# Graph attention layer in float32 on one core: an eight-bank PSUM ring, a reordered neighbour sum, a size test by transpose, and a rearranged last batch

### What does this kernel compute?

```python
Wh = jnp.matmul(h, W)                                   # (32, 512, 1024) x (1024, 1024)
Wh = Wh.reshape(B, N, H, F).transpose(0, 2, 1, 3)
Wh1 = jnp.matmul(Wh, a[:, :, :F, :])
Wh2 = jnp.matmul(Wh, a[:, :, F:, :])
e = jax.nn.leaky_relu(Wh1 + Wh2, negative_slope=ALPHA)
mask = (adj == 0)[:, None, :, :]
att = jnp.where(mask, NEG_INF, e)
att = jax.nn.softmax(att, axis=-1)
att = att * adj_weight[:, None, :, :]                   # adj_weight is adj
h_prime = jnp.matmul(att, Wh)
h_prime = h_prime.transpose(0, 2, 1, 3).reshape(B, N, H * F)
return jax.nn.elu(h_prime)
...
x = _layernorm(x + _L0_gnn_ref(x, adj, adj, L0_gnn_W, L0_gnn_a), axis=-1)
```

### Which lines change?

Five things are done. The tile units gets all eight banks, the transposes of the wide run sharing the upper four of them; in run 0 both kinds of unit go round all eight, so a sum unit waits for the score of the Wh unit in its bank, and a Wh unit for the sum unit of the batch before. In run 0 the sum units come in the order (0,0), (1,0), (0,1), (1,1), (2,0), ... as (t, c). The reduction of the size over the partitions is no longer a GpSimd partition_all_reduce: VectorE copies it over 128 columns, TensorE transposes that into a bank, VectorE takes the maximum and sets the flag. In the last batch row tiles 2 and 3 of the ELU have their own space (x_joined and adj_int, no longer in use) in place of the two slots of p_sb, GpSimd adds the residual for tiles 0 and 1 and VectorE for 2 and 3, and VectorE's order of that work is another. The tiles size to wide_flag, 44 bytes of a partition in all, move from ahead of adjT to behind ident, and zero, eps and minus_half further back.

```diff
         adjT_b = sb("adjT_b", [P, 2, T, P], BF16)
-        size = sb("size", [P, T], F32)
-        size_max = sb("size_max", [P, T], F32)
-        size_top = sb("size_top", [P, 1], F32)
-        size_all = sb("size_all", [P, 1], F32)
-        wide_flag = sb("wide_flag", [P, 1], I32)
         adjT = sb("adjT", [P, T, T, P], F32R)
...
         ident = sb("ident", [P, P], F32)
-        zero = sb("zero", [P, 1], F32)
-        eps = sb("eps", [P, 1], F32)
-        minus_half = sb("minus_half", [P, 1], F32)
+        size = sb("size", [P, T], F32)
+        size_max = sb("size_max", [P, T], F32)
+        size_top = sb("size_top", [P, 1], F32)
+        size_all = sb("size_all", [P, 1], F32)
+        wide_flag = sb("wide_flag", [P, 1], I32)
         e_row = sb("e_row", [P, T, H], F32)
...
-        units = ps("units", [P, R, BANK], F32)
-        xT_ps = ps("xT_ps", [P, C, KC * P], F32)
-        adjT_ps = ps("adjT_ps", [P, 2, T * P], F32)
+        units = ps("units", [P, U, BANK], F32)
+        xT_ps = units[:, R:R + C, :]
+        adjT_ps = units[:, R + C:R + 2 * C, :]
...
+        def ring(run):
+            return U if run == 0 else R
+        def agg_order(run):
+            if run == 0:
+                return [(0, 0), (1, 0), (0, 1), (1, 1), (2, 0), (2, 1), (3, 0), (3, 1)]
+            return [(t, c) for t in range(T) for c in range(C)]
+        def agg_place(run, t, c):
+            return agg_order(run).index((t, c))
+        def last_p(t):
+            if t == 2:
+                return x_joined[:, :, :].rearrange("p k i -> p (k i)")
+            return adj_int[:, :, :].rearrange("p s n -> p (s n)").bitcast(F32)
...
                 batches(pool, batch, run)
-                if run == 0:
-                    pool.wait_ge(size_top_done, 1)
-                    pool.partition_all_reduce(size_all[:, :], size_top[:, :], P, bass.bass_isa.ReduceOp.max
-                                              ).then_inc(size_all_done, 1)
-                    pool.wait_ge(size_all_done, 1)
-                    pool.tensor_scalar(wide_flag[:, :], size_all[:, :], WIDE, None, ALU.is_ge).then_inc(wide_done, 1)
...
                 residual(q_last, 1, 1)
-                norm_factors(q_last, 1, 0)
-                residual(q_last, 1, 2)
-                for t in range(1, T):
+                for t in range(T):
                     norm_factors(q_last, 1, t)
...
-                pool.nop().then_inc(res_done, 1)
+                pool.nop().then_inc(res_done, T - 2)
                 whole(run)
...
                 u = C * t + c
-                bank = units[:, u % R, :]
-                if u >= R:
+                bank = units[:, u % ring(run), :]
+                if u >= ring(run):
...
-                    pe.wait_ge(v_done, 16 * q + 8 * s - R + u + 1)
+                    pe.wait_ge(v_done, 16 * q + 8 * s - ring(run) + u + 1)
                 for k in range(K):
...
             def agg_unit(q, s, t, c, run):
-                a_unit = C * t + c
-                bank = units[:, a_unit % R, :]
-                if a_unit < R:
-                    pe.wait_ge(prod_done, 16 * q + 8 * s + R + a_unit + 1)
+                place = agg_place(run, t, c)
+                bank = units[:, place % ring(run), :]
+                if place < ring(run):
+                    pe.wait_ge(prod_done, 16 * q + 8 * s + U - ring(run) + place + 1)
                 else:
-                    pe.wait_ge(v_done, 16 * q + 8 * s + a_unit - R + 1)
+                    pe.wait_ge(v_done, 16 * q + 8 * s + place - R + 1)
...
                     turn_x(qn, sn, 0, 1)
-                for t in range(T):
-                    for c in range(C):
-                        agg_unit(q, s, t, c, run)
+                for place, (t, c) in enumerate(agg_order(run)):
+                    if run == 0 and not more and place == R:
+                        turn_sizes(q, s)
+                    agg_unit(q, s, t, c, run)
+            def turn_sizes(q, s):
+                pe.wait_ge(size_spread, 1)
+                pe.wait_ge(v_done, 16 * q + 8 * s + 1)
+                pe.transpose(units[:, 0, 0:P], prod[:, 0:P], ident[:, :]).then_inc(size_turned, 1)
...
-            def split_wh(q, s, t, c):
+            def split_wh(q, s, t, c, run):
                 u = C * t + c
                 act.wait_ge(wh_summed, 16 * q + 8 * s + u + 1)
-                act.activation(wh_hi[:, t, cols(c)], units[:, u % R, :], ACT.Identity).then_inc(wh_hi_done, 1)
-            def exp_v(q, s, t, before):
-                n = 8 * q + 4 * s + t
-                act.wait_ge(v_done, 16 * q + 8 * s + 2 * t + 2)
+                act.activation(wh_hi[:, t, cols(c)], units[:, u % ring(run), :], ACT.Identity
+                               ).then_inc(wh_hi_done, 1)
+            def exp_v(q, s, t, before, run):
+                n = 8 * q + 4 * s + t
+                act.wait_ge(v_done, 16 * q + 8 * s + agg_place(run, t, 1) + 1)
                 if before > 1 or t > 1:
...
+            def last_exp_v(q, s, t, run):
+                n = 8 * q + 4 * s + t
+                p = last_p(t)
+                act.wait_ge(v_done, 16 * q + 8 * s + agg_place(run, t, 1) + 1)
+                act.activation(p, v_sb[:, t, :], ACT.Relu, scale=-1.0).then_inc(below_done, 1)
+                act.wait_ge(below_done, n + 1)
+                act.activation(p, p, ACT.Exp, scale=-1.0).then_inc(exp_done, 1)
...
                 batches(act, batch, run)
-                for t in range(1, T):
-                    exp_v(q_last, 1, t, 2)
+                exp_v(q_last, 1, 1, 2, run)
+                for t in range(2, T):
+                    last_exp_v(q_last, 1, t, run)
                 for t in range(T):
...
-            def split_wh(q, s, t, c, before):
+            def split_wh(q, s, t, c, before, run):
                 u = C * t + c
...
                 dve.wait_ge(wh_hi_done, n_u + 1)
-                dve.tensor_tensor(wh_lo[:, t, cols(c)], units[:, u % R, :], wh_hi[:, t, cols(c)].bitcast(F32),
+                dve.tensor_tensor(wh_lo[:, t, cols(c)], units[:, u % ring(run), :], wh_hi[:, t, cols(c)].bitcast(F32),
                                   ALU.subtract).then_inc(wh_lo_done, 1)
...
                 dve.tensor_tensor(prod[:, :].rearrange("p (h f) -> p h f", f=F),
-                                  units[:, u % R, :].rearrange("p (h f) -> p h f", f=F),
+                                  units[:, u % ring(run), :].rearrange("p (h f) -> p h f", f=F),
                                   a_sum[:, HC * c:HC * (c + 1), :], ALU.mult).then_inc(prod_done, 1)
...
-            def scale(q, s, t, c, before):
-                a_unit = C * t + c
-                dve.wait_ge(agg_summed, 16 * q + 8 * s + a_unit + 1)
-                if a_unit == 0:
+            def scale(q, s, place, before, run):
+                t, c = agg_order(run)[place]
+                dve.wait_ge(agg_summed, 16 * q + 8 * s + place + 1)
+                if place == 0:
                     dve.wait_ge(coef_done, 2 * q + s + 1)
...
                 dve.tensor_tensor(v_sb[:, t, cols(c)].rearrange("p (h f) -> p h f", f=F),
-                                  units[:, a_unit % R, :].rearrange("p (h f) -> p h f", f=F),
+                                  units[:, place % ring(run), :].rearrange("p (h f) -> p h f", f=F),
                                   coef[:, t, HC * c:HC * (c + 1)].unsqueeze(2).to_broadcast([P, HC, F]),
...
                         row_bounds(q, s)
-                    split_wh(q, s, t, 1, before)
+                    split_wh(q, s, t, 1, before, run)
                     if before > 0 and t < T - 1:
...
                 coefs(q, s, before)
-                scale(q, s, 0, 0, before)
-                scale(q, s, 0, 1, before)
+                for place in range(3):
+                    scale(q, s, place, before, run)
                 if run == 0:
...
-                        dve.wait_ge(size_max_done, B)
-                        dve.tensor_reduce(size_top[:, :], size_max[:, :], AX.X, ALU.max
-                                          ).then_inc(size_top_done, 1)
+                        spread_sizes()
                 if before > 0:
...
                     wait_for_stats(qp, 1 - s, T - 1, before)
-                scale(q, s, 1, 0, before)
+                scale(q, s, 3, before, run)
                 if before > 0:
                     row_stats(T - 1)
-                scale(q, s, 1, 1, before)
+                if more and run == 1:
+                    qn, sn = (q, 1) if s == 0 else (q + 1, 0)
+                    split_x(qn, sn, 0, True)
+                scale(q, s, 4, before, run)
+                scale(q, s, 5, before, run)
                 if not more:
                     elu(q, s, 0)
-                elif run == 1:
-                    qn, sn = (q, 1) if s == 0 else (q + 1, 0)
-                    split_x(qn, sn, 0, True)
-                scale(q, s, 2, 0, before)
-                scale(q, s, 2, 1, before)
+                scale(q, s, 6, before, run)
                 if not more:
```

(48 more changed lines are left out.)

### What did one profiled run look like?

How to read it: one execution, slowest core, us unless ns; L and a number is a source line. 1 busy time by engine, 2 the same in 40 slices (tenths; PEclk the granted TensorE clock), 3 DMA queues, 4 the chain that set the end, 5 groups by cost and what they waited for, 6 DMA issues and landing times.

```text
span 1972.2 us, 27306 instructions
## 1 busy us (share of the span) xinstructions
PE 1895.2 (96%) x8208; PEld 1538.2 (78%) x8208; DVE 1616.3 (82%) x2799; ACT 1173.0 (59%) x1583; POOL 646.1 (33%) x650
## 2 busy tenths in 40 slices
PE   8999999999999999999999999999999999999993
PEld 7877787777877778877778877778777788777782
DVE  6878887888888888878888888888888888888875
ACT  6555665566655566655666655666655666555653
POOL 0232332333333233333334333333332343333343
PEclk9999999999999999999999999999999999999996
DMA  7454544445444545444454445454444554445531
GB/s 222 112 123 141 140 120 120 120 141 138 130 124 122 140 134 138 130 120 120 141 138 132 131 122 134 141 138 120 130 119 134 141 137 127 120 130 141 139 97 55
DMA packets 389488, 256.28 MB, mean 130 GB/s; under 512 B 338128, under 2 KB 338128, under 8 KB 389328
## 3 DMA queue, kind: packets, MB, share of 16 engines
q1 hardware_dynamic: 389456, 255.91, 47.0%
HBM read 105.91 MB, written 67.11 MB: 88 GB/s over the span
## 4 chain that ended last, share of the span: by engine, by line
PE 35%; DVE 21%; DMA 11%; issue 11%; POOL 10%; ACT 8%; SPq 3%; DVEq 1%; ACTq 0%; POOLq 0%
PE units L445 20%; PE units L469 15%; DMA turning<-turning 9%; ACT turning L527 5%; POOL rstd L355 4%; DVE xT_lo L665 4%; DVE wh_lo L688 3%; DVE prod L693 3%; POOL var_eps L352 3%; ACT wh_hi L575 2%; DMA x_sb<-in_x 2%; DVE seen L711 2%; SPq L245 2%; DVE stats L815 2%; POOL shift L361 1%
## 5 line engine op out<-in xcount | busy, mean ns | idle before, releaser
L445 PE MATMUL units<-w_hi,xT_hi 128*128 128x512 f32 x2048 | 798.3, 390 | 2.1 <-DVE w_lo L909 2.1
L445 PE MATMUL units<-w_hi,xT_lo 128*128 128x512 f32 x2048 | 798.2, 390 | 0.0
L445 PE MATMUL units<-w_lo,xT_hi 128*128 128x512 f32 x2048 | 798.2, 390 | 0.0
L445 PEld LDWEIGHTS units<-w_hi,xT_hi 128*128 128x128 f32 x2048 | 385.1, 188 | 82.8 <-DVE xT_lo L665 2.5
L445 PEld LDWEIGHTS units<-w_hi,xT_lo 128*128 128x128 f32 x2048 | 385.0, 188 | 80.7
L445 PEld LDWEIGHTS units<-w_lo,xT_hi 128*128 128x128 f32 x2048 | 385.1, 188 | 80.4
L469 PE MATMUL units<-wh_hi,adjT 128*128 128x512 f32 x1024 | 411.7, 402 | 36.7 <-DVE v_sb L796 20.9
L345 POOL TENSOR_TENSOR x_sb<-p_sb,x_sb 128x1024 f32<-128x1024 f32 x127 | 329.7, 2596 | 311.0 <-DVE p_sb L805 310.6
L469 PE MATMUL units<-wh_lo,adjT 128*128 128x512 f32 x1024 | 405.3, 396 | 0.0
L352 POOL TENSOR_TENSOR var_eps<-mean_var,eps 128x1 f32<-128x1 f32 x128 | 83.3, 650 | 962.8 <-DVE mean_var L826 962.8
L665 DVE TENSOR_TENSOR xT_lo<-x_joined,xT_hi 128x512 fp32r<-128x512 f32 x252 | 303.0, 1245 | 0.4
(11 more groups left out here) (55 smaller groups left out, 1366.4 us busy)
## 6 DMA issues: line engine op xcount, KB each, us to landing
x_sb<-in_x SPq DMA_DIRECT2D x128, 512.0 KB, 3.4
out<-x_sb SPq DMA_DIRECT2D x128, 512.0 KB, 2.6
adj_int<-in_adj SPq DMA_DIRECT2D x128, 256.0 KB, 2.8
v_sb<-in_W SPq DMA_DIRECT2D x8, 256.0 KB, 6.5
x_sb<-in_W SPq DMA_DIRECT2D x8, 256.0 KB, 7.1
adjT_b<-adj_b SPq DMA_TRANSPOSE x128, 2.5
turning<-turning SPq DMA_TRANSPOSE x126, 4.5
p_sb<-in_a SPq DMA_DIRECT2D x1, 1024.0 KB, 10.3
```

Of the source, the lines that this page charges most:

```text
L445: mm = pe.matmul(bank, xs[:, t % 2, k, :], ws[:, k, cols(c)], start=(k == 0 and i == 0), stop=(k == K - 1 and i == 2))
```

### How long did it take before?

| what | before |
|---|---|
| time, median of 3 | 1976.11 us (1975.05 to 1978.82) |
| span of the profiled execution | 1972.2 us |
| PE (matmul) busy | 1895.2 us, 96% |
| DVE busy | 1616.3 us, 82% |
| ACT busy | 1173.0 us, 59% |
| POOL busy | 646.1 us, 33% |
| granted TensorE clock, stretch 60 to 1860 us | 1.00 |
| PE busy in the stretch 60 to 960 us | 880.33 us of 900.00 |
| PE busy from 1948 us to the end | 0.00 us |
| DMA | 256.28 MB, mean 130 GB/s |

### Did it help?

Change in run time: -3.8%.

The changed kernel takes 1899.47 us (median of 4, 1898.75 to 1899.64) against 1975.58 us (4 executions of the kernel before beside it). The ratio is 0.9617, with a 95% interval of 0.9606 to 0.9628: faster by 76 us. The forecast was 1911 us in a range of 1901 to 1927, so the direction was right and the gain was larger than the range allowed.

A forecast was written before the change was run, and what follows sets the result against it. The prediction took TensorE to bound the kernel and summed 1976 - 43 (waits) - 11 (end of last batch) = 1922 us without the address gain, 1910 with it; it forecast 1911 us, range 1901 to 1927.

The forecast's parts named there:

- step 2: Neighbour sum: eight banks and (1,0) second would remove nearly all of 43 us of waits, VectorE keeping up at 82%.
- Step 1: TensorE's waits in the neighbour sum: 20.9 + 15.8 = 36.7 us idle plus 6 us of slower first matmuls.
- the forecast's own way: Pricing waits in the neighbour sum as idle time plus 0.11 us for each slow restart.
- Step 3: Neighbour sum: moving adjT off its odd address could give 6 ns on 2048 matmuls, 12 us, a little better than even.
- Step 4: End of the last batch: VectorE's statistics would end near 1951.5 instead of 1962.27, 11 us less.
- The rival: TensorE's clock held back to 0.96 once gaps go: 77 us more, 1987 us; chance of slower 0.02.

### Why the gain was larger than forecast

**The main cause of the 76 us** is that TensorE, which bounds the kernel, no longer waits in the neighbour sum. In nearly every batch it had waited there twice: at the 15th matmul for the low part of the last Wh unit, and at the 33rd for a PSUM bank that VectorE frees only once the batch's coefficients exist. These waits, 54.2 us in all by the starts of the matmuls, became 4.2 us, so 50.0 of the 74.5 us between the two profiled spans are theirs. Another 13.7 us came from the address of the stationary operand, and 9.8 us from the end of the last batch. Undoing one part at a time in the changed kernel: with four banks instead of eight it took 1963.14 us (64 more), with the sum's units in their natural order 1925.58 (26 more), with adjT moved by 32 bytes 1914.12 (15 more), and with the reduction over partitions back on GpSimd 1908.77 (9 more), all against 1899.47. These add up to more than 76 because the banks and the order are not independent (step 2).

**Step 1, what the waits cost: wrong in size, and this is the step that failed.** The forecast took the 36.7 us of idle time that the page shows, plus 6 us for slower first matmuls, 43 us. The starts of the matmuls say 54.2 us, of which 50.0 went. The missing part is overlap: a matmul's record is 0.39 us long (its end is modelled by the profile) and the next one normally starts 0.23 us after it, so each wait begins 0.16 us before the record of the last matmul ends, and that stretch is not idle on the page. Some 60 waits of 0.16 us are 10 us; about 1 us more is matmuls at half clock, which the starts count too. The Trainium skill, "TensorE: Matmul & The Clock Gate", section "Step-by-step: what each phase is for", describes this: the last column still has to propagate through the array, and that drain is hidden under the next matmul. The rows agree that there is an overlap, 0.39 against 0.23 us. The changed kernel with the natural order again tested the ways of counting: its idle time rose by 17.2 us, by the forecast's own way with the slow restarts that makes about 20.5, its loss by starts rose by 24.0, and its time by 26. With the 10 us added, the sum of the forecast would have been near 1900, just below its range.

The other terms nearly cancelled: the address gave 2 us more than its term, the end of the last batch 1 less, the transpose of the sizes, which the forecast put at nothing, cost 1.3 us, and 2.3 us were in no term. The single value of 1911 us also took the address in full, though the forecast gave it little more than an even chance; without it the forecast would have been 1922.

**Step 2, that eight banks and the new order would remove nearly all of the waits: right.** In the changed kernel the sum of a batch runs on past the point where it had waited for the coefficients:

```profile
1051.96 0.39 PE L483 MATMUL units<-wh_lo,adjT 128*128 128x512 f32 x1
1052.18 0.39 PE L483 MATMUL units<-wh_hi,adjT 128*128 128x512 f32 x1
1052.18 0.23 DVE L809 TENSOR_TENSOR z_sum<-z_part 128x64 f32<-128x64 f32 x1
...
1053.03 0.22 DVE L818 TENSOR_TENSOR coef<-powers,z_sum 128x64 f32<-128x64 f32 x1
```

The 33rd matmul of that sum starts at 1052.18 us, 0.22 us after the 32nd and 0.85 us before the coefficients are even formed. VectorE kept up, at 85% of the span. One wait of the sum is left, 2.2 us of idle time in the third batch.

What the forecast did not see is that the two waits were one loss. The mean time from one batch to the next, by the start of each batch's sum, in one execution each (the kernel before with adjT moved by 32 bytes, the changed kernel, and the changed kernel with four banks or with the natural order):

| | natural order | new order |
|---|---|---|
| four banks | 60.06 us (adjT moved) | 60.14 us |
| eight banks | 58.98 us | 58.16 us |

With four banks the order is worth nothing: the bank is freed when the coefficients exist, and the 33rd matmul comes 9.0 us (natural order) and 9.1 us (new order) after the sum begins on the mean of the batches, so whatever is saved ahead of that point is waited away at it. With eight it is worth 0.8 us in each batch. Had only one of the two been made, the forecast's way of adding them would have been wrong.

**Step 3, that the address could give 12 us, a little better than even: it did, 13.7 us, in part by luck.** The distance between starts in the sum fell from 0.2334 to 0.2267 us, the distance in Wh, and moving adjT by 32 or by 64 bytes in the changed kernel, with no other operand of these matmuls moved, brought back 0.2332 us and 15 us each time. The forecast spoke of an odd address; that the change put adjT on a multiple of 128 bytes, and not on an odd multiple of 64, which costs as much as an odd multiple of 32, followed from nothing in its reasoning. In the kernel before, moving adjT by 32 bytes was worth only 6.6 us: the waits took part of it, growing from 54.2 to 57.6 us, and the spacing fell only to 0.2292. The Trainium skill, "SBUF — State Buffer", section "Operand start alignment", asks that an operand start at a multiple of its element size, and says that this is about legality and not speed. Every address here is such a multiple, and the pace still differed, 0.2332 against 0.2267 us.

**Step 4, the end of the last batch, 11 us: nearly right, 9.8 us.** GpSimd's reduction held the residuals back for 13.5 us (1934.62 to 1948.17 in the kernel before), and with it given back VectorE again waited 9.74 us for GpSimd. From the last coefficients to VectorE's last statistics the reduction alone accounts for 8.3 of 8.9 us; the rearrangement adds 0.6 with the reduction on GpSimd, and what it adds without it was not tried. The forecast's 11 us of VectorE's work were counted wrongly and came out right: it named three pairs of ELU and residual besides four statistics, which at 1.2 us for a step and 1.4 for a tile's statistics would be 13 us, while the trace has two pairs, and the stretch from 1876.24 to 1888.00 us lasted 11.8. The Trainium skill, "GPSIMD Engine Reference", section "Instruction dispatch", says that the first call of a freshly loaded kernel costs about 6 us without an instruction in the profile. The idle time before the reduction, put down to issue, was 5.69 us in the kernel before and 5.72 us with the reduction given back, which fits it; no run separates it further.

**The rival, a clock held back when the gaps are gone, did not come.** The mean granted clock was 1.00 from 60 to 1850 us, with TensorE busy 840.00 of 840.00 us in the stretch from 960 to 1800. It was at half (0.50, 1.2 GHz) once in either kernel, for 3.4 us: from 177.4 us before and from 175.1 us after, in both cases around the end of a wait of over 2 us in the third batch's sum, and it cost 1.1 to 1.6 us.

### What carries over to other kernels?

Where TensorE is the bound, price a wait by the distance between the starts of its matmuls, not by the idle time of the page; with matmuls of 512 columns the page showed 36.7 of 54.2 us as idle. Before pricing one wait of a batch, look for the later one that the same batch must meet in any case: only what moves that one, here more banks, turns earlier savings into time. A cross-partition reduction of one column on GpSimd cost 0.38 us of busy time in the profile and held the engine for 13.5 us, so ask what stands behind it in that engine's queue.

### What was not expected of the hardware?

- The address of a stationary operand changes the pace of a stream of 512-column matmuls by 3%: 0.2267 us between starts with adjT at 172160 (a multiple of 128 bytes), 0.2332 us at 172192 (odd multiple of 32) and 0.2332 us at 172224 (odd multiple of 64), with no other operand of these matmuls moved (tiles behind adjT moved by 64 and by 128 bytes). At 172352 (also an odd multiple of 64), in the kernel with four banks and the tiles behind adjT moved along, it was 0.2292 us. The mechanism is open, as is what made that last case faster; other addresses were not tried.
- After a wait the stream does not resume at full pace at once: the first start after the restart comes 0.34 us on in place of 0.23 (1025.98 to 1026.32 us in the changed kernel with four banks), and in that kernel the next distance is 0.235 us, the median over the batches, reaching 0.227 after about ten.
- With TensorE busy for 840.00 of 840.00 us the granted clock stayed at 1.00, and the only stretch at half clock between the first sum and the last, 3.4 us long in the kernel before and in the changed one, began around the end of a wait of over 2 us. With the natural order and eight banks a wait of the same kind in the same batch, 2.02 us idle, was followed by none, so such a wait does not always bring it.
